# A third stage of 32 single-stream items, five in flight, in place of 16 passes over two streams

## What was changed

The third stage becomes a loop over 32 items of one stream. In each step five items are in flight at different points: v (gather and weighted sum), w (two normalizations), x (products and attention), y (last attention units, projection, third normalization, router) and z (gate, last layer, store). Every engine runs one fixed interleaving of their operations. PSUM banks belong to operations and no longer to streams: A0 and A1 serve normalizations and products, two banks the scores, one the turned scores, one the sums and values. The operands of a unit turn in rings of three. Key ranges start at 0, 32 and 48, without padding, and the band masks accordingly, so an image has three value products in place of five. The diff, cut to its core:

```diff
-KPAD = 224
-NWIN = (NQB + 1) // 2
+STARTS = (0, 32, 48)
...
 NROWS = sum(n for _, n in ROWS.values())
+def window(b):
+    return next(j for j, w in enumerate(STARTS)
+                if w <= max(0, b * QB - WIN) and min(S, (b + 1) * QB + WIN) <= w + KW)
...
-        ITEMS = [(u, s) for u in range(NU) for s in range(2)]
...
+        S0, S1, XB, VB = P[1][0][:, 0, :], P[1][0][:, 1, :], P[1][1][:, 0, :], P[1][1][:, 1, :]
+        def score_bank(x, u):
+            return (S0, S1)[(x.s + u) % 2][:, 0:UB * KW]
...
+        def c_steps(eng, step):
+            def still(t):
+                step(*[Item((t - k) // 2, (t - k) % 2) if 0 <= t - k <= LAST else None for k in range(C_LAG + 1)])
+            for t in range(C_LEAD):
+                still(t)
+            with eng.Fori(C_LEAD // 2, ITERS - 1) as i:
+                for c in range(2):
+                    step(*[Item(i + (c - k) // 2, (c - k) % 2) for k in range(C_LAG + 1)])
+            for t in range(LAST - 1, LAST + C_LAG + 1):
+                still(t)
...
+            def diagonal(x, u):
+                if u == 0:
+                    pool.wait_ge(q_ready, x.upto(1, 1))
+                if u >= RING or x.old(1):
+                    pool.wait_ge(scores_done, x.upto(NU, u + 1 - RING))
...
+            def step(v, w, x, y, z):
+                if x:
+                    diagonal(x, 0)
+                    diagonal(x, 1)
+                if v:
+                    gather(v, range(0, 4))
+                if x:
+                    for u in range(2, 6):
+                        diagonal(x, u)
+                if v:
+                    gather(v, range(4, 12))
+                if x:
+                    for u in range(6, NU):
+                        diagonal(x, u)
+                if v:
+                    weighted_sum(v)
+            c_steps(pool, step)
...
+            def values_in(x, r, bank):
+                for w in range(UB):
+                    m, j = (r * UB + w) // NWIN, (r * UB + w) % NWIN
+                    last = nc.tensor.matmul(bank[0:KW, 0, w * D:(w + 1) * D],
+                                            xq[x.s][:, m, STARTS[j]:STARTS[j] + KW], w_qkv[:, 2 * D:3 * D],
+                                            start=True, stop=True)
+                last.then_inc(val_done, 1)
...
+            def scores(x, u):
+                if u >= 2 or x.old(1):
+                    pe.wait_ge(ex_ready, x.upto(NU, u - 1))
...
+                pe.wait_ge(qdiag_ready, x.upto(NU, u + 1))
...
+            def turn(x, u):
+                if u or x.old(1):
+                    pe.wait_ge(ext_ready, x.upto(NU, u))
+                pe.wait_ge(ex_ready, x.upto(NU, u + 1))
+                for b in range(UB):
+                    done = nc.tensor.transpose(XB[0:KW, b * 128:(b + 1) * 128], ex[u % RING][:, b, :], C("ident"))
...
+            def values(x, u):
+                need = max(m * NWIN + window(qb) for m, qb in blocks(u)) // UB
+                if u in (0, 1, 3, 5):
+                    pe.wait_ge(val_ready, x.upto(NWIN, need + 1))
+                if u or x.old(1):
+                    pe.wait_ge(head_step, x.upto(HEAD * NU, HEAD * u))
+                pe.wait_ge(ext_ready, x.upto(NU, u + 1))
...
+            def step(v, w, x, y, z):
+                if x:
+                    pe.wait_ge(xq_ready, x.upto(1, 1))
+                    query_or_key(x, 0, A1)
+                    if w:
+                        pe.wait_ge(prec_ready, w.upto(1, 1))
+                    values_in(x, 0, A0)
+                if y:
+                    turn(y, 7)
+                    values(y, 6)
+                if x:
+                    pe.wait_ge(val_ready, x.upto(NWIN, 1))
+                    query_or_key(x, 1, A0)
+                    pe.wait_ge(q_ready, x.upto(1, 1))
+                    values_in(x, 1, A1)
+                if y:
+                    turn(y, 8)
+                    values(y, 7)
+                if x:
+                    scores(x, 0)
+                    pe.wait_ge(val_ready, x.upto(NWIN, 2))
+                    values_in(x, 2, A1)
+                if y:
+                    values(y, 8)
+                if x:
+                    scores(x, 1)
+                if z:
+                    gates(z, A0)
+                if x:
+                    scores(x, 2)
+                if y:
+                    pe.wait_ge(att_ready, y.upto(NU, NU))
+                    if x:
+                        pe.wait_ge(val_ready, x.upto(NWIN, 3))
+                    project(A1, w_att[:], att[y.s][:]).then_inc(proj_done, 1)
+                if x:
+                    turn(x, 0)
+                if z:
+                    pe.wait_ge(gate_ready, z.upto(1, 1))
+                    last_layer(z, A0)
+                if y:
+                    pe.wait_ge(h3_ready, y.upto(1, 1))
+                    project(A1, C("center"), h3[y.s][:]).then_inc(norm5_pe, 1)
+                if x:
+                    turn(x, 1)
+                    values(x, 0)
+                if y:
+                    if z:
+                        pe.wait_ge(out_step, z.upto(IMGS + 1, IMGS))
+                    pe.wait_ge(norm5_act, y.upto(3, 1))
+                    project(A0, C("mean"), sq5[:]).then_inc(norm5_pe, 1)
+                if x:
+                    scores(x, 3)
+                    values(x, 1)
+                    turn(x, 2)
+                    scores(x, 4)
+                if w:
+                    if y:
+                        pe.wait_ge(xm_ready, y.upto(1, 1))
+                    elif x:
+                        pe.wait_ge(val_ready, x.upto(NWIN, 3))
+                    pe.wait_ge(prec_ready, w.upto(1, 1))
+                    project(A1, C("center"), prec[:]).then_inc(norm3_pe, 1)
+                if x:
+                    turn(x, 3)
+                    values(x, 2)
+                if w:
+                    if y:
+                        pe.wait_ge(norm5_act, y.upto(3, 2))
+                    elif x:
+                        pe.wait_ge(k_ready, x.upto(1, 1))
+                    pe.wait_ge(norm3_act, w.upto(3, 1))
+                    project(A0, C("mean"), sq3[:]).then_inc(norm3_pe, 1)
+                if x:
+                    scores(x, 5)
+                    values(x, 3)
+                    scores(x, 6)
+                if y:
+                    if w:
+                        pe.wait_ge(norm3_act, w.upto(3, 2))
+                    router(y, A0)
+                if x:
+                    turn(x, 4)
+                    scores(x, 7)
+                if w:
+                    pe.wait_ge(h2_ready, w.upto(1, 1))
+                    project(A1, C("center"), h2[w.s][:]).then_inc(norm4_pe, 1)
+                if x:
+                    values(x, 4)
+                    turn(x, 5)
+                if w:
+                    if y:
+                        pe.wait_ge(pick_step, y.upto(PICK, 1))
+                    pe.wait_ge(norm4_act, w.upto(3, 1))
+                    project(A0, C("mean"), sq4[:]).then_inc(norm4_pe, 1)
+                if x:
+                    scores(x, 8)
+                    turn(x, 6)
+                if v:
+                    if w:
+                        pe.wait_ge(norm4_act, w.upto(3, 2))
+                    elif v.old(1):
+                        pe.wait_ge(prec_ready, v.upto(1, 0))
+                    moe(v, A0)
+                if x:
+                    values(x, 5)
+            c_steps(pe, step)
...
+            def exps(x, u):
+                if u >= RING or x.old(1):
+                    act.wait_ge(ext_done, x.upto(NU, u + 1 - RING))
+                act.wait_ge(min_ready, x.upto(NU, u + 1))
...
+            def step(v, w, x, y, z):
+                if y:
+                    turned(y, 6)
+                if x:
+                    query(x, A1)
+                    value(x, 0, A0)
+                if y:
+                    turned(y, 7)
+                    exps(y, 8)
+                if x:
+                    key(x, A0)
+                if y:
+                    turned(y, 8)
+                if z:
+                    act.wait_ge(pick_step, z.upto(PICK, 7))
+                    nc.scalar.activation(p16[:], l16[:], ACT.Exp, accum_out=g16[:]).then_inc(pick_exp, 1)
+                if x:
+                    value(x, 1, A1)
+                    exps(x, 0)
+                    value(x, 2, A1)
+                    exps(x, 1)
+                    turned(x, 0)
+                if y:
+                    square(y, sq5, A1, norm5_pe, norm5_act)
+                if x:
+                    turned(x, 1)
+                    exps(x, 2)
+                if y:
+                    inverse_root(y, r5, A0, norm5_pe, norm5_act)
+                if x:
+                    turned(x, 2)
+                    exps(x, 3)
+                if w:
+                    square(w, sq3, A1, norm3_pe, norm3_act)
+                if x:
+                    exps(x, 4)
+                    turned(x, 3)
+                if w:
```

(182 more changed lines are left out.)

633 lines of the change are left out of this document (182 added, 451 removed).

## The computation

```python
# third stage, for h (128 images, 144 tokens, 128 features); x is the input of the experts' layer
x = _ln(moe + x, ln3_g, ln3_b)                    # moe: two chosen rows of the experts' output, weighted
h = h + x
qkv = (_layernorm(h) @ w_qkv + b_qkv).reshape(B, S, 3, H, hd)      # H = 8, hd = 16
scores = einsum("bshd,bswhd->bshw", q, k_win) / hd ** 0.5          # w: keys from -32 to +32
attn = softmax(where(valid, scores, -1e9))
h = h + einsum("bshw,bswhd->bshd", attn, v_win).reshape(B, S, D) @ w_out + b_out
xm = _layernorm(h)
scores = softmax(mean(xm, axis=1) @ Wg + bg)                       # one choice an image
idx = argmax(scores)
h = h + scores[idx] * (xm @ We[idx] + be[idx])
```

## The kernel as it stood

| quantity | value |
|---|---|
| median of 3 runs | 3456.49 us (3455.52 to 3457.01) |
| profiled execution | 3448.56 us, span 3446.7 us |
| TensorE matmul, weight load | 2971.7 us (86%), 2176.9 us (63%) |
| VectorE, ScalarE, GpSimd | 1839.7 (53%), 1832.0 (53%), 1285.9 us (37%) |
| chain that ended last | TensorE 59%, VectorE 15%, issue 13%, ScalarE 8% |
| third stage | from about 1890 us to the end |

### Profiler output for the unedited kernel

The page is one execution under the profiler, slowest core; times in us unless marked ns, Lnnn a source line. Parts: engine busy times, 40 slices in busy tenths (PEclk is TensorE's granted clock), DMA queues, the critical chain, the costliest instruction groups (busy, mean ns, idle before and its releaser), DMA issues.

```text
span 3446.7 us, 83750 instructions
## 1 busy us (share of the span) xinstructions
PE 2971.7 (86%) x32639; PEld 2176.9 (63%) x32639; DVE 1839.7 (53%) x4182; ACT 1832.0 (53%) x3437; POOL 1285.9 (37%) x1252
## 2 busy tenths in 40 slices
PE   6999999989899859999997588888888888888887
PEld 4666666666666537667765466665666666666665
DVE  4888888888788731111111145554544444455455
ACT  4776776777676623333332355545555544555554
POOL 1455555656556520000000644444334443334420
PEclk9999999999999979999999799999999999999998
DMA  3222222212212135555544111110111111111010
GB/s 115 87 78 71 95 74 80 91 68 91 79 68 74 37 95 151 145 143 148 150 143 126 38 42 41 42 42 21 37 37 43 43 43 40 41 40 42 23 36 22
DMA packets 108643, 248.16 MB, mean 72 GB/s; under 512 B 21985, under 2 KB 39265, under 8 KB 104289
## 3 DMA queue, kind: packets, MB, share of 16 engines
q1 hardware_dynamic: 83808, 206.37, 18.7%
q0 software_dynamic: 24576, 37.80, 4.2%
HBM read 173.56 MB, written 70.52 MB: 71 GB/s over the span
## 4 chain that ended last, share of the span: by engine, by line
PE 59%; DVE 15%; issue 13%; ACT 8%; SPq 2%; POOL 1%; DMA 1%; DVEq 0%; another core or an unknown queue 0%; ACTq 0%; POOLq 0%
PE psum L1128 8%; PE psum L496 8%; PE psum L1139 8%; PE psum L1460 7%; PE psum L1556 4%; PE psum L1545 4%; PE psum L1569 3%; PE psum L1580 2%; DVE acc L788 2%; PE psum L1522 2%; PE psum L1454 2%; PE psum L223 2%; DVE unit L799 1%; PE psum L1486 1%; PE psum L514 1%
## 5 line engine op out<-in xcount | busy, mean ns | idle before, releaser
L1387 POOL DMA_INDIRECT ycho<-expert_out,place x384 | 365.7, 952 | 1171.4 <-DVE place L1707 1089.0
L1026 POOL DMA_INDIRECT expert_in<-rows,slot_i x384 | 444.6, 1158 | 132.6 <-issue 112.0
L1634 ACT ACTIVATE ex<-psum,smin 128x96 f32<-128x96 f32 x1152 | 296.3, 342 | 302.2 <-DVE smin L1750 265.0
L1169 ACT ACTIVATE hid<-psum,w_blk 128x512 f32<-128x512 f32 x320 | 219.9, 687 | 422.3 <-PE psum L1128 422.3
L496 PE MATMUL psum<-xn,w_in 128*128 128x288 f32 x1024 | 306.3, 424 | 32.6 <-DVE xn L847 14.8
L1128 PE MATMUL psum<-x_t,w_blk 128*128 128x512 f32 x640 | 305.6, 610 | 2.2 <-DMA w_blk<-w_exp_in 2.2
L1139 PE MATMUL psum<-w_blk,hid 128*128 128x128 f32 x2560 | 299.2, 275 | 0.1
L1757 DVE RECIPROCAL inv<-psum 128x64 f32<-128x64 f32 x288 | 160.1, 556 | 254.6 <-PE psum L1580 136.4
L1139 PEld LDWEIGHTS psum<-w_blk,hid 128*128 128x128 f32 x2560 | 292.3, 192 | 0.8 <-issue 0.5
L1460 PE MATMUL psum<-kpad,qdiag 32*32 32x96 f32 x9216 | 283.2, 255 | 9.6 <-issue 9.3
L1002 POOL TENSOR_TENSOR unit<-unit 128x576 f32<-128x576 f32 x64 | 126.6, 1978 | 393.6 <-ACT unit L663 281.6
(11 more groups left out here) (241 smaller groups left out, 6123.6 us busy)
## 6 DMA issues: line engine op xcount, KB each, us to landing
xin<-x_in SPq DMA_DIRECT2D x32, 1716.0 KB
w_blk<-w_exp_in SPq DMA_DIRECT2D x80, 578.0 KB, 4.3
rows_in<-expert_in SPq DMA_DIRECT2D x80, 256.0 KB, 3.4
expert_out<-rows_out SPq DMA_DIRECT2D x80, 256.0 KB, 4.4
h_dram<-h SPq DMA_DIRECT2D x32, 288.0 KB
x_dram<-x SPq DMA_DIRECT2D x32, 288.0 KB
h1c<-h_dram SPq DMA_DIRECT2D x32, 288.0 KB, 3.5
x2c<-x_dram SPq DMA_DIRECT2D x32, 288.0 KB, 3.8
```

What stands on the lines that cost most here:

```text
L1026: pool.indirect_dma_start(out=expert_in[:, :], out_offset=bass.IndirectOffsetOnAxis(ap=slot_i[z.s][:, n:n + 1], axis=0), in_=rows[z.s][:, ...
L1169: nc.scalar.activation(hid[s][:, c, :], HB[s][c % 2], ACT.Gelu_apprx_tanh, bias=w_blk[s][:, FF + FC * D + c:FF + FC * D + c + 1]).then_inc ...
L1387: pool.indirect_dma_start(out=ycho[s][:, k, :], out_offset=None, in_=expert_out[:, :], in_offset=bass.IndirectOffsetOnAxis(ap=place[s][:, ...
L1634: done = nc.scalar.activation(ex[s][u % 2][:, b, :], score_bank(u, s)[:, b * KW:(b + 1) * KW], ACT.Exp, bias=smin[s][u % 2][:, b:b + 1], s ...
```

## Measured

Slower: a run takes 2.0% more time than it did.

The changed kernel took 3524.73 us, the median of 8 runs (3516.19 to 3533.61), against 3456.57 us before on the same chip: a ratio of 1.0195, 95% interval 1.0179 to 1.0211. It is 2% slower, and lies 255 us above the range that was forecast.

A forecast was written before the change was run, and what follows sets the result against it. TensorE's work was taken to bound the third stage, with order costing time: 3456 us, less 317 us over sixteen passes (94.4 to 74.6 us each), plus 25 us drain, gives 3164 us; expected 3165 us, between 3085 and 3270 us.

The forecast's parts named there:

- the price of an item: Third stage: one item priced as TensorE work alone, 33.9 us, plus a tenth for gaps: 37.3 us, against 47.2 before.
- The tenth: Third stage: estimated allowance for gaps from single banks, two score banks and five engines in fixed order, 33.9 to 37.3 us.
- The work itself: TensorE per item: nine units 19.2 us, nine projections 9.2, value products 2.7, last layer, turning and routing 2.8; sum 33.9.
- the waits of the normalizations: Between third-stage passes both streams wait together; the new order puts each wait behind attention units of another item.
- the two waits from which it was argued: Third stage of the kernel before: 3.59 us for h2 and 3.72 us for xpad, given as examples of normalization waits.
- TensorE's clock was taken as full: Third stage: granted clock noted as 0.92 before; the price of an item holds no term for a lower clock.
- The attention runs without gaps: Inside a 94.4 us pass of the kernel before, attention has no gaps; a unit repeats every 2.13 us.
- The rival that was named: Single-stream chain no longer overlaps a second stream's: unit 5.4 us, item 48 us, time near 3505 us; slower had chance 0.05.

## Looking back

### Why the prediction was wrong

The forecast was 3165 us, 8% faster; the kernel took 3525 us, 2% slower. The main cause is GpSimd's indirect gathers, which the new order issues four and then eight in a row, beside TensorE's runs of short matmuls. In and just after such a burst TensorE halts inside runs of matmuls that wait for no other engine, ScalarE and VectorE stand still with it, and TensorE's clock then stands at 1.2 instead of 2.4 GHz (0.50 granted from 2652 to 2661 us, after such a burst). With plain loads of as many bytes from fixed rows, issued by SyncE, in place of the gathers the changed kernel took 3116 us (0.901 of the kernel before on the same chip), and without the gathers 3113 us (0.913 on another chip). With the same twelve gathers spread in groups of one to three over the item it took 0.977 (0.975 to 0.979) of the kernel before. These runs changed nothing on TensorE. So bunching makes an estimated four tenths of what the gathers cost here (from 1.0195 to 0.977, of 1.0195 to 0.913, the first of these on another chip than the others); the rest goes only with the gathers themselves.

Point by point:

- The step that failed is the price of an item: TensorE's work alone, and a tenth on top for the gaps that single banks and a fixed order on five engines leave. The tenth, 3.4 us, was meant for handshakes (waits of the engines for each other), and the handshakes kept to it: all waits of TensorE on other engines make 7.8 us of 400, 1.0 us an item. What GpSimd's gathers do to the other engines was put at nothing. They left gaps of 5.9 us an item inside or just ahead of runs of matmuls (46.3 us of 400), and a lower clock behind them.
- The work itself, 33.9 us an item from the rows of the kernel before, was nearly right. With the gathers replaced by plain loads an item takes 34.6 us from one output projection to the next, and 40.3 us with the end of the loop in it, 37.4 us on average, and TensorE is busy for 34.9 us of that. The forecast allowed 37.3 us. That these averages agree so closely is luck: the handshakes took 0.6 us an item of the 3.4 us allowed for them (6.3 us of 400), and the loop's end, which no term held, took 2.9 us (half of 5.8).
- That the waits of the normalizations would be hidden was right. In the kernel before without gathers one such wait alone, for the first normalization's output (h2), still makes 22.3 us of 400, and in the changed kernel without gathers the only wait on another engine makes 6.2 us. But one of the two waits from which it was argued was for the most part not one of order: the 3.72 us for the second normalization's output (xpad) stand in a burst of twelve gathers in the kernel before, where ScalarE begins 3.51 us late with its input ready. Without gathers the longest such wait is 1.4 us.
- TensorE's clock was taken as full. Its mean was 0.86 in the stretch from 2400 to 2800 us, and 0.96 with plain loads. Of the 13.6 us an item between these two kernels (51.0 less 37.4) TensorE is idle for 6.4 us (8.9 against 2.5), of which the gaps make 5.9 us, and busy for 7.2 us more (42.1 against 34.9) with the same work. By the mean clocks, with half speed for the rest, the clock makes an estimated 5.6 us of the latter (0.14 x 51.0 less 0.04 x 37.4); what is left is not assigned. Which stretches ran at half clock follows the gaps: in the changed kernel the scores at 2655.15 us, right after the gaps, take 0.88 us for 13 records, as long as 32 take at full clock.
- "The attention runs without gaps" was read from the part of a pass where a gather comes every 2.2 us. Eleven microseconds earlier in the same pass, with one every 1.55 us, the trace of the kernel before has gaps of 0.42 and 0.44 us inside runs. They were passed over; they were the sign of what the change was about to bunch. The kernel before without its gathers takes 0.964 of its time, so it paid for them too.
- The rival that was named, a chain of a single stream that no longer overlaps, gave 3505 us, near the time that came, and that is luck. It is not what happened: without gathers the same chain, with the same banks, takes 0.913 of the kernel before.
- The sum over the stage closes. From the first output projection (1991.70 us) to the last (3502.80 us) lie 31 items of 48.7 us; 31 x (48.7 - 37.3) = 353 us, of the 360 us by which the forecast was low.

That the loads of h1 and x2, which start at about the same time as the first gathers, cause the gaps was tried and fell: without them the gaps stay (31.9 us of 400 in the scores, against 28.9), and the time is 1.025 of the kernel before.

What stays open is how a gather halts the engines. TensorE's halts come in steps of 0.71 us, a few instructions to a step, in runs that wait for no data, which looks like a shortage of instructions; no run here shows that it is one, and two things speak against a shortage on TensorE alone. ScalarE and VectorE stand still as well, each before one operation whose input is ready, and go on within 0.2 us of TensorE (2655.29, 2655.30 and 2655.15 us). And the trace shows no packet of the instruction queue between 2642.5 and 2657 us, so none arrives as the halts end. The runs show that GpSimd's gathers do it, that bunching them makes it worse, and that neither the bytes nor the number of pieces does it; whether it is the engine that issues, the length of the burst or the scattered rows they do not separate. The Trainium skill, "GPSIMD Engine Reference", section "When to use GPSIMD", says that for a transfer that GpSimd issues, two of its own cores generate the descriptors; no run here shows them at work, or that they cause the halts.

### What to carry to other kernels

When a change moves DMA issues of one engine, look in the trace at what the other engines do while such issues run, above all at gaps inside runs of instructions that wait for nothing: gaps of 0.4 us beside a gather every 1.55 us became 5.9 us an item when the gathers were bunched. Indirect gathers from GpSimd were better spread than bunched here (0.977 against 1.0195), and best absent (0.913); where TensorE runs few, long matmuls a burst of twelve still held ScalarE up for 3.5 us. Where the rows are known without an index, a plain load from SyncE did no harm (0.901). A wait in a profile can be a halt: the 3.72 us for the second normalization were put down to order and came mostly from a burst of gathers. When a new order gains nothing, take the transfers away once before blaming the order: it was worth 217 us against the old order without its gathers.

### What the runs showed of the hardware that was not expected

- The halts strike three engines at once. At the end of six bursts of eight one after the other (2450 to 2703 us) ScalarE's inverse root and VectorE's reciprocal begin within 0.02 us of each other (2450.58 and 2450.59, 2498.63 and 2498.64, up to 2703.22 and 2703.23 us), after some 6.5 and 8 us of idle time, though their inputs come from different products.
- The halts have a rhythm. The weight loads of the halted run start at 2649.47, 2650.18, 2650.89, 2651.60 and 2652.31 us, 0.71 us apart, and the halts at other places keep multiples of it (2697.39, 2698.81, 2699.53, 2700.25 us).
- The end of the loop costs far more than its jump. TensorE stands still for 3.2 us (2620.99 to 2624.18), then runs the next item's first matmuls at a low clock (0.57 granted from 2624 to 2628 us; four query records in 2.26 us, 1.24 at full clock). With plain loads an item with the loop's end in it takes 5.8 us more than one without (40.3 against 34.6). The Trainium skill, "Runtime: NRT & Kernel Launch", section "Instruction fetch mechanics", says that a taken branch whose target lies outside the current window must fetch it before execution goes on; the trace agrees that there is a stall, 3.2 to 3.9 us here.
- A VectorE operation on two SBUF tiles (h2, 128x576) takes 0.81 us in the kernel before and 1.96 us in the changed kernel, with or without gathers, where it stands beside GpSimd's weighted sum of 2.75 and 2.21 us. TensorE waits 0.57 us an item for it. No run took the two apart.
